# Window attention with softmax steps in halves, and the next image's convolutions placed in parts between row sums

## What was changed

In attention each of VectorE's two half additions is followed by a drain and the maximum of that half; GpSimd subtracts and multiplies in two halves, each with a semaphore step of its own; TensorE's transposes of windows 0 and 1 wait for the first half of the multiplication and those of 2 and 3 for the second. The exponential, the sum and the reciprocal stay whole. In the deformable stage the convolution parts of chunks 0 and 3 are cut as those of chunks 1 and 2 are: in chunk 0 the first piece comes after row sum 3 and the second after row sum 4, in chunk 3 after row sums 2 and 4. Chunks 1 and 2 keep their places.

```diff
--- before.py
+++ after.py
@@ -221,6 +221,13 @@
             store(NP - 1, 1)
             sp.wait_ge(s_st, 32 * NP)
 
+        def half(t, k):
+
+            return t.rearrange("p (g b x) m -> p b g x m", g=2, b=2)[:, k]
+
+        def half1(t, k):
+            return t.rearrange("p (g b x) -> p b g x", g=2, b=2)[:, k].unsqueeze(3).to_broadcast([P, 2, 8, TOK])
+
         def window_rows(p, s):
             return frame[:, p, 7 * s + 3:7 * s + 10, 3:59].rearrange("p i (w j) -> p w i j", j=7)
 
@@ -293,8 +300,8 @@
                 for w in range(4):
                     use = ("pT", (a, w))
                     free_bank(pe, v, m, use)
-                    if w == 0:
-                        pe.wait_ge(s_prob, BATCHES * m + a + 1)
+                    if w % 2 == 0:
+                        pe.wait_ge(s_prob, 2 * (BATCHES * m + a) + 1 + w // 2)
                     for r in range(4):
                         k = 16 * (r // 2) + 4 * w + 2 * (r % 2)
                         mm = pe.transpose(bank(v, use)[:, 128 * r:128 * r + 128], prob[:, a % 4, k:k + 2, :], ident[:])
@@ -381,7 +388,7 @@
                 ins.then_inc(s_act, 1)
 
             def exps(m, n):
-                act.wait_ge(s_sub, BATCHES * m + n + 1)
+                act.wait_ge(s_sub, 2 * (BATCHES * m + n + 1))
                 act.activation(prob[:, n % 4, :, 0:TOK], shifted[:], ACT.Exp).then_inc(s_exp, 1)
 
             def turned(v, m, a):
@@ -448,16 +455,17 @@
                 first, last = v == "first", v == "last"
                 for n in places(first, last):
                     if n < BATCHES:
-                        pool.wait_ge(s_max, BATCHES * m + n + 1)
-
                         if not (first and n == 0):
                             pool.wait_ge(s_exp, BATCHES * m + n)
-                        nc.gpsimd.tensor_tensor(shifted[:], score[:, n % 2], smax[:, n % 2].unsqueeze(2).to_broadcast([P, 32, TOK]),
-                                                ALU.subtract).then_inc(s_sub, 1)
+                        for k in range(2):
+                            pool.wait_ge(s_max, 2 * (BATCHES * m + n) + k + 1)
+                            nc.gpsimd.tensor_tensor(half(shifted[:], k), half(score[:, n % 2], k), half1(smax[:, n % 2], k),
+                                                    ALU.subtract).then_inc(s_sub, 1)
                     if n <= BATCHES and not (first and n == 0):
                         pool.wait_ge(s_sum, BATCHES * m + n)
-                        pr = prob[:, (n - 1) % 4, :, 0:TOK]
-                        nc.gpsimd.tensor_tensor(pr, pr, rsum[:, (n - 1) % 2].unsqueeze(2).to_broadcast([P, 32, TOK]), ALU.mult).then_inc(s_prob, 1)
+                        for k in range(2):
+                            pr = half(prob[:, (n - 1) % 4, :, 0:TOK], k)
+                            nc.gpsimd.tensor_tensor(pr, pr, half1(rsum[:, (n - 1) % 2], k), ALU.mult).then_inc(s_prob, 1)
                     if n == 4 and not first:
                         evacuated(pool, v, m, ("proj", -1))
                         turn_back(1 - p)
@@ -523,19 +531,20 @@
 
             def add_max(v, m, n):
                 if not (v == "first" and n < 2):
-                    dve.wait_ge(s_sub, BATCHES * m + n - 1)
+                    dve.wait_ge(s_sub, 2 * (BATCHES * m + n - 1))
                 for k in range(2):
                     dve.wait_ge(s_sc, 2 * (BATCHES * m + n) + k + 1)
                     dve.tensor_tensor(score[:, n % 2].rearrange("p (g b x) m -> p b g (x m)", g=2, b=2)[:, k], psS[:, 2 * k:2 * k + 2, 0:HEADS * TOK],
                                       table[:, 2 * (n // 2 == STEPS - 1) + n % 2].rearrange("p g (b w) h m -> p b g (w h m)", b=2)[:, k],
                                       ALU.add).then_inc(s_add, 1)
-                dve.drain()
-                dve.tensor_reduce(smax[:, n % 2], score[:, n % 2], AX.X, ALU.max).then_inc(s_max, 1)
+                    dve.drain()
+                    dve.tensor_reduce(smax[:, n % 2].rearrange("p (g b x) -> p b g x", g=2, b=2)[:, k], half(score[:, n % 2], k), AX.X,
+                                      ALU.max).then_inc(s_max, 1)
 
             def invert_sum(v, m, n):
                 dve.wait_ge(s_exp, BATCHES * m + n + 1)
                 if not (v == "first" and n < 2):
-                    dve.wait_ge(s_prob, BATCHES * m + n - 1)
+                    dve.wait_ge(s_prob, 2 * (BATCHES * m + n - 1))
                 dve.tensor_reduce(rsum[:, n % 2], prob[:, n % 4, :, 0:TOK], AX.X, ALU.add)
                 dve.drain()
                 dve.reciprocal(rsum[:, n % 2], rsum[:, n % 2]).then_inc(s_sum, 1)
@@ -832,6 +841,8 @@
                     mm = add(6, minus if j < R else ident, x[:, 0], x[:, 1], j == 0, j == T)
                 mm.then_inc(s_fin, 1)
 
+            CONV = ((3, 4), (2, 4), (1, 3), (2, 4))
+
             def spread_far(m):
                 pe.wait_ge(s_far, m + 1)
                 wait(pe, s_out, 2 * (CH * m + 1))
@@ -867,12 +878,10 @@
                                 pe.wait_ge(s_read, m + 1)
                             if r == 1 and not start:
                                 finish(CH * m if c else CH * m - CH, c - 1 if c else 3)
-                            if follows and c in (1, 2) and r in (3 - c, 5 - c):
-                                convolve(*ahead_of, first=(r == 3 - c), second=(r == 5 - c))
+                            if follows and r in CONV[c]:
+                                convolve(*ahead_of, first=(r == CONV[c][0]), second=(r == CONV[c][1]))
                             if r == 4 and c == 1:
                                 spread_far(m)
-                        if follows and c in (0, 3):
-                            convolve(*ahead_of)
 
             pairs(pe, body)
             finish(CH * (B - 1), 3)
```

## What the kernel has to compute

```python
# layer 1: 7x7 windows, 8 heads, 49 tokens, head size 8
attn = jnp.einsum('whnd,whmd->whnm', q, k)
attn = attn + rel_pos_bias + mask
attn = jax.nn.softmax(attn, axis=-1)
x = jnp.einsum('whnm,whmd->whnd', attn, v)
x = x @ proj_weight.T + proj_bias
# layer 2: offsets by a 3x3 convolution, bilinear samples there
offsets = lax.conv_general_dilated(x, kernel, ...) + bias
coords = clip(offs + grid)
mapped = vals_t + (vals_b - vals_t) * frac[..., 1]
# layer 3: grouped 1x1/3x3/1x1 branches; layer 4: nearest code of 256
```

## Where the time went without the edit

| | before |
|---|---|
| median of 3 runs | 6904.85 us (6892.25 to 6910.67) |
| profiled execution | 6856.35 us, span 6854.5 us |
| TensorE / VectorE busy in the span | 82% / 73% |
| ScalarE / GpSimd busy in the span | 52% / 39% |
| one subtraction / one multiplication on GpSimd | 2.822 / 2.864 us |
| one exponential on ScalarE | 1.553 us |
| one half addition / one maximum on VectorE | 0.960 / 1.786 us |
| sum / reciprocal of a batch on VectorE (about 805 us into the span) | 1.78 / 0.35 us |
| 16 transposes / 32 score matmuls of a batch there | 3.65 / 1.56 us |

### Its profile

The page is one execution under the profiler, slowest core; times in us unless marked ns, Lnnn a source line. Parts: engine busy times, 40 slices in busy tenths (PEclk is TensorE's granted clock), DMA queues, the critical chain, the costliest instruction groups (busy, mean ns, idle before and its releaser), DMA issues. The chain is left out here.

```text
span 6854.5 us, 240594 instructions
## 1 busy us (share of the span) xinstructions
PE 5640.0 (82%) x103779; PEld 3879.1 (57%) x103779; DVE 4973.8 (73%) x8502; ACT 3545.9 (52%) x5176; POOL 2704.7 (39%) x1572
## 2 busy tenths in 40 slices
PE   6888888888886889888998898887899968666665
PEld 4666666666664666666666666663555546333332
DVE  7888888888884777777777777778222245888887
ACT  5777777777775655665566556653332323111110
POOL 5766666676774111221121111210000000677777
PEclk9999999999998999999999999999999989666666
DMA  1101011010102232233222322227455555444443
GB/s 34 31 24 32 23 33 32 23 33 23 32 22 47 45 67 52 51 58 69 52 52 57 70 51 52 58 49 167 98 113 112 114 163 197 114 132 127 132 124 97
DMA packets 380025, 490.28 MB, mean 72 GB/s; under 512 B 295648, under 2 KB 331744, under 8 KB 360544
## 3 DMA queue, kind: packets, MB, share of 16 engines
q1 hardware_dynamic: 353376, 449.37, 27.9%
q0 software_dynamic: 25600, 25.74, 1.6%
HBM read 342.80 MB, written 132.11 MB: 69 GB/s over the span
## 5 line engine op out<-in xcount | busy, mean ns | idle before, releaser
L1890 POOL DMA_INDIRECT qu_code<-in_emb_t,qu_index x800 | 755.7, 945 | 1499.7 <-DVE qu_index L2016 1319.2
L1095 DVE TENSOR_TENSOR df_terms<-df_dxy,df_wt 128x1568 f32<-128x1568 f32 x512 | 1025.4, 2008 | 3.6
L455 POOL TENSOR_TENSOR at_shifted<-at_score,at_smax 128x1568 f32<-128x1568 f32 x256 | 722.4, 2822 | 624.8 <-DVE at_smax L533 622.0
L1001 POOL TENSOR_TENSOR df_dy<-df_xd 128x600 f32<-128x600 f32 x64 | 177.7, 2776 | 1960.5 <-PE df_ps L811 1921.2
L781 PE MATMUL df_ps<-df_xc,df_wc 64*64 64x392 f32 x9216 | 865.8, 499 | 83.0 <-issue 55.3
L300 PE MATMUL at_psR<-at_ident,at_prob 128*128 128x128 f32 x4096 | 582.9, 291 | 247.0 <-POOL at_prob L460 142.1
L810 PE MATMUL df_ps<-df_terms,df_minus 64*64 64x196 f32 x5120 | 618.3, 345 | 189.6 <-DVE df_rows L1104 164.2
L460 POOL TENSOR_TENSOR at_prob<-at_prob,at_rsum 128x1568 f32<-128x1568 f32 x256 | 733.1, 2864 | 1.1 <-DVE at_rsum L541 1.1
L300 PEld LDWEIGHTS at_psR<-at_ident,at_prob 128*128 128x128 f32 x4096 | 472.2, 148 | 320.4 <-ACT at_on L397 124.6
L781 PEld LDWEIGHTS df_ps<-df_xc,df_wc 64*64 64x64 f32 x9216 | 398.8, 134 | 445.9 <-issue 322.9
L912 ACT ACTIVATE df_u<-df_ps,df_bc 64x84 f32<-64x84 f32 (+3 forms) x768 | 259.5, 338 | 742.4 <-PE df_ps L781 705.8
(11 more groups left out here) (259 smaller groups left out, 12989.0 us busy)
## 6 DMA issues: line engine op xcount, KB each, us to landing
qu_z<-z SPq DMA_DIRECT2D x64, 1568.0 KB, 6.6
df_ahead<-x SPq DMA_DIRECT2D x64, 826.0 KB, 15.3
df_raw<-x SPq DMA_DIRECT2D x64, 826.0 KB, 10.9
br_x<-x SPq DMA_DIRECT2D x128, 392.0 KB, 5.4
z<-br_z SPq DMA_DIRECT2D x256, 196.0 KB
x<-at_frame SPq DMA_DIRECT2D x16, 1740.5 KB
at_xtok<-in_x SPq DMA_DIRECT2D x32, 784.0 KB, 8.2
x<-df_x2o SPq DMA_DIRECT2D x64, 392.0 KB, 4.0
```

Of the source, the lines that this page charges most:

```text
L455: nc.gpsimd.tensor_tensor(shifted[:], score[:, n % 2], smax[:, n % 2].unsqueeze(2).to_broadcast([P, 32, TOK]), ALU.subtract).then_inc(s_su ...
L1095: dve.tensor_tensor(terms[:, (5 * c + j) % 4].rearrange("p t (y x) -> p t y x", x=W), taps, wt[:, c % 2, 1].rearrange("p t (y x) -> p t y ...
L1890: pool.indirect_dma_start(out=code[0:rows, p, n, :], out_offset=None, in_=A["emb_t"], in_offset=bass.IndirectOffsetOnAxis(ap=index[0:rows, ...
```

## A guess before measuring

A ring of waits, no full engine, was taken to pace attention: 2.7 less 0.6 us in three batches, 0.7 a batch, 180 us, cut to 100. With 0 from the deformable stage: 6805 us, from 6730 to 6890.

## Timing with the edit

Run time went down by 1.1%.

| | before | after |
|---|---|---|
| timed the first time | 6905.6 us median of 4 (6892.3 to 6910.7) | 6823.6 us median of 4 (6818.4 to 6841.8) |
| ratio the first time | | 0.9894, 95% interval 0.9881 to 0.9908 |
| timed again | 6872.9 us median of 10 (6866.0 to 6880.9) | 6811.7 us median of 5 (6799.9 to 6826.8) |
| ratio again | | 0.9916, 95% interval 0.9902 to 0.9929 |
| profiled execution's span | 6854.5 us | 6822.9 us |

The kernel became faster by 82 us the first time, and by 61 us when both kernels were timed again beside the last three experiments. The profiled execution of the kernel before took 6856.4 us, some 50 us less than its timed ones of the first time, so the two traces differ by only 32 us.

The account below looks back on a forecast made before the run.

Parts of the forecast that it names:

- 100 us from attention: Attention: 180 us reckoned from the shorter cycle of waits, cut to a little over half, 100 us.
- nothing from the deformable stage: Deformable stage: all matmuls stay, TensorE is busy 2162 of 2470 us and its long stall stays; 0 us, 20 either way.
- the ring: Attention: waits among GpSimd, ScalarE, TensorE and VectorE set the pace, some 25 us for three batches, 8.4 us each.
- 0.2 foreseen: Attention: each further GpSimd instruction costs about 0.2 us, judged from 0.5 us for 168 elements beside 2.82 for 1568.
- 0.15 foreseen: Attention: a second maximum on VectorE costs some 0.15 us.
- 0.7 us each: Attention: net 2.7 less 0.6 us in three batches gives 0.7 us a batch, 180 us in all.
- 1.3 us from the subtraction: Attention: the subtraction's first half runs under the second addition and maximum, taking about 1.3 us out of the cycle.
- 1.4 us from the earlier transposes: Attention: TensorE's transposes start one half multiplication, 1.4 us, earlier.
- The strongest way to be slower: Attention: VectorE, 83% busy, sets the pace; extra drain and maximum cost 0.15 to 0.3 us a batch; about 6950 us; slower 0.07.

Follow-up runs that it names:

- the last three experiments: On another chip: 96 idle TensorE instructions on the kernel before, 6929.0 us; attention's halves with one TensorE wait a batch, 6848.6 us; the whole change again, 6811.7 us.

## Review

### Why the prediction was right in its total and wrong in its terms

The prediction was 6805 us, from 6730 to 6890, all of it from attention. The kernel took 6823.6 us (ratio 0.9894), so direction and range held. The sum behind it did not: it had 100 us from attention and nothing from the deformable stage, and both terms were off. That the total lies within 19 us of the forecast is in part luck: attention gave less than half of its term, and the deformable stage lost some 40 us and regained more, of which the prediction knew nothing.

These are the parts as the runs measured them. Each ratio is to the kernel before on the same chip. Stage times are from one trace each, and the deformable stage of the whole change differed by 24 us between two traces of it (2406 and 2382 us), so smaller differences of that column show nothing by themselves.

| what differs from the kernel before | kernel against before | attention, us | deformable, us |
|---|---|---|---|
| nothing | 1 | 2099 | 2413 |
| maximum and subtraction by halves | 0.9955 | 2079 | 2399 |
| multiplication by halves, transposes wait twice a batch | 1.0069 | 2101 | 2452 |
| both, TensorE waits once a batch | 0.9970 | 2076 | 2404 |
| both, transposes wait twice a batch, as in the change | 1.0013 | 2052 | 2456 |
| only 96 idle instructions on TensorE ahead of the deformable stage | 1.0077 | 2103 | 2468 |
| only the convolutions' places | 0.9962 | 2100 | 2400 |
| the whole change | 0.9916 | 2054 | 2382 |

**The main cause of the outcome.** Two gains and one loss. Attention's stage is 43 to 47 us shorter. Its second wait per batch makes TensorE's program 96 instructions longer. In the loop of the deformable stage TensorE has stalls in which it waits for no other engine (marked "issue" in the views). They sit at fixed places of its program, and the longer program moves them out of a convolution and into a row sum, which VectorE waits for. With the old places of the convolutions that costs 43 us there and left attention's part with no gain at all (1.0013); 96 idle instructions alone lengthened the stage by 55 us, and the same halves with one wait and no instruction more brought it back to 2404 us. With the new places the same shifted code takes 2382 to 2406 us instead of 2456, so the placement is what brings the gain home: 0.9916 for the whole against 1.0013 for attention's part alone, some 67 us.

**Right: what the ring is made of.** The prediction said that GpSimd waits for the maximum and TensorE for the probabilities, and that a half subtraction can run under the second addition and maximum. With the halves GpSimd's wait for the maximum fell from 360 to 207 us of the 1200 looked at. The costs of cutting were also right: 0.19 us for a subtraction (0.2 foreseen), 0.15 us for the maximum (0.15 foreseen).

**Wrong: 100 us for attention; it was 43 to 47.** The step that failed took a ring of waits as what sets the pace of all 256 batches, at 0.7 us each, discounted to 0.4. The stage got 0.17 to 0.18 us a batch. The time from one batch's inverted sum to the next, averaged over twelve image pairs from the middle of each trace, shows where:

| interval after batch | 0 | 1 | 2 | 3 | 4 | 5 | 6 | 7 | 8 | 9 | 10 | 11 | 12 | 13 | 14 | 15 |
|---|---|---|---|---|---|---|---|---|---|---|---|---|---|---|---|---|
| before, us | 7.2 | 7.4 | 6.6 | 7.0 | 12.7 | 7.9 | 7.6 | 7.9 | 7.6 | 7.9 | 7.9 | 9.9 | 5.7 | 12.1 | 9.9 | 6.8 |
| after, us | 5.9 | 7.5 | 6.4 | 7.1 | 12.5 | 8.1 | 7.0 | 8.1 | 7.0 | 8.1 | 7.6 | 9.4 | 6.0 | 11.6 | 10.3 | 7.1 |

Up to batch 10 the even intervals gain 0.2 to 1.3 us and the odd ones lose 0.1 to 0.2; the last five go either way. The odd intervals hold one more instruction pair of VectorE, the residual and its statistics, and there VectorE waits for no other engine. This is the timeline of VectorE in the kernel after; the columns are start, length, instruction:

```profile
816.39 0.51 DVE L557 TENSOR_TENSOR at_frame<-at_psR,at_frame 128x392 f32<-128x392 f32 x1
816.99 0.57 DVE L560 BATCH_NORM_STATS2 at_st<-at_frame 128x6 f32<-128x392 f32 x1
817.48 0.96 DVE L537 TENSOR_TENSOR at_score<-at_psS,at_table 128x784 f32<-128x784 f32 x1
818.52 0.97 DVE L541 TENSOR_REDUCE at_smax<-at_score 128x16 f32<-128x784 f32 x1
819.41 0.96 DVE L537 TENSOR_TENSOR at_score<-at_psS,at_table 128x784 f32<-128x784 f32 x1
820.47 0.97 DVE L541 TENSOR_REDUCE at_smax<-at_score 128x16 f32<-128x784 f32 x1
821.35 1.77 DVE L548 TENSOR_REDUCE at_rsum<-at_prob 128x32 f32<-128x1568 f32 x1
823.20 0.35 DVE L550 RECIPROCAL at_rsum<-at_rsum 128x32 f32<-128x32 f32 x1
823.47 0.91 DVE L537 TENSOR_TENSOR at_score<-at_psS,at_table 128x784 f32<-128x784 f32 x1
```

From 816.4 to 823.5 us no instruction waits for another engine: the interval takes the 7.1 us that VectorE's own work takes. VectorE was busy 84% of attention before and 86% after. The other limit is three intervals of each image pair, of 10 to 13 us, which a shorter softmax doesn't touch: after batch 4 VectorE waits for the store of the finished images (45.7 us in the 1200 before, 47.8 us after), and after batches 13 and 14 come the next pair's group norm, for whose coefficients ScalarE waited 39.9 us before and 43.7 us after, and the first scores behind it.

These are VectorE's longest waits over all of attention, the kernel before first:

```profile
DVE at_score L529 <- PE at_psS L286: 113.8, 74, 8.0
DVE at_st L501 <- DMA mv<-at_mv: 62.5, 11, 6.6
DVE at_frame L548 <- PE at_psR L323: 48.9, 17, 4.3
DVE at_st L501 <- PE at_psR L243: 30.6, 46, 1.7
...
DVE at_st L509 <- DMA mv<-at_mv: 74.4, 14, 5.6
DVE at_score L537 <- PE at_psS L293: 73.6, 37, 7.6
DVE at_frame L557 <- PE at_psR L330: 45.1, 16, 3.7
```

Sorted by interval, VectorE's waits in those three fell only from 190 to 185 us, and in the other thirteen from 76 to 11 us. The 76 us, in a stage of 2100, are about all that the halves could take from VectorE, and its second maxima cost 39 us of them (256 times 0.15). That leaves an estimate of 37 us, somewhat below the 43 to 47 measured, and it says that little is left to gain there from shorter waits. That VectorE's own work is the floor is read from the traces; no run shortened it.

**Wrong: each half had a value of its own.** The prediction took 1.3 us from the subtraction and 1.4 us from the earlier transposes as terms that add. The maximum and subtraction by halves alone shortened attention by 20 us; the multiplication by halves alone by nothing (2101 us against 2099). With both, but transposes that wait for the whole multiplication, it was 2076 us, and only with both and the early transposes 2052. An earlier start of the transposes is worth 24 us with the subtraction in halves, and nothing with it whole.

**Wrong: 0 us, 20 either way, for the deformable stage.** The argument was that the matmuls stay the same and TensorE is full. That was nearly so for the placement alone (13 us in the trace, 25 in timed runs). What it left out is that an edit in one stage can change the next one through the length of the program. The idle time of TensorE in the deformable stage shows it. These are lines of the waits view (total us, times, longest), for the kernel before; L781 is a convolution, L810 a row sum:

```profile
PE df_ps L810 <- DVE df_rows L1104: 165.0, 40, 6.3
PE df_ps L781 <- issue: 52.3, 29, 3.2
PE df_ps L810 <- issue: 34.8, 27, 4.2
```

and for the kernel before with 96 idle instructions ahead of the stage, where L812 and L813 are row sums:

```profile
PE df_ps L812 <- DVE df_rows L1106: 183.9, 48, 6.3
PE df_ps L813 <- issue: 63.3, 18, 4.5
PE df_ps L812 <- issue: 43.4, 19, 3.6
```

Before, 29 of the stalls fell in convolutions and cost 1.8 us each, and 27 short ones in row sums 1.3 us each. Shifted, nearly all fall in row sums, and they are fewer and longer: 18 cost 3.5 us each and 19 cost 2.3, and the waits for VectorE, which works on those sums, grow by 19 us. Most of it is one place of the loop: TensorE's instruction 35545, passed 14 times, took 21 us while it lay in a convolution and 56 us in a row sum. In all TensorE stood idle 269 us before and 309 us with the shift. The stage is 55 us longer; the remaining 14 us are in the matmuls' own busy time (2145 and 2159 us), at a mean granted clock of 0.95 and 0.94. In timed runs the kernel with the 96 instructions took 56 us more, about 15 of them the waits' own time ahead of the stage.

The Trainium skill, page "Runtime: NRT & Kernel Launch", section "Instruction fetch mechanics", says that each engine's instructions are streamed in blocks of 256 and that a taken branch to a target outside the current window forces a fetch before execution can go on. The compiled programs and the traces agree with this: in all nine traces, shifted or not, the two large stalls of the loop are at instructions 32985 and 35545, which are 2560 or ten times 256 apart, and in the kernel before a smaller one stands at 32729, one block of 256 earlier. The third stall, at the loop's first matmul, goes with the loop from instruction 31985 to 32081, which would fit the taken branch; no run tested that. The same section calls the cost of crossing a block boundary mostly hidden; here the stalls of this kind cost TensorE 88 us before and 109 us with the shift, in a stage of 2400.

**The strongest way to be slower, as the prediction had it,** was VectorE setting attention's pace, for about 6950 us. It does set it in the odd intervals up to batch 9, and there the change costs 0.1 to 0.2 us, about as foreseen; the even ones outweigh it. The kernel can lose by another way that the prediction did not name: with the multiplication by halves alone it took 1.0069 of the time, all of it in the deformable stage.

**What stays open.** Why the new places of the convolutions are worth 50 to 74 us with the shifted code and 13 us without it, by traces, was not taken apart. Only one shift, of 96 instructions, was tried, and no run had attention's halves and the new places without it. In the whole change the stalls are still in row sums (42.7 us for 16 and 37.4 us for 17), yet TensorE's idle time is 276 us against 302 us in attention's part alone, and its matmuls are busy 2106 us against 2154. Why the whole gained 82 us the first time and 61 us the second was not looked into either; the kernel before alone differed by 33 us between the two.

### What to carry to other kernels

A wait of one engine for another is worth its length only where no engine's own work fills the period: list the period of each batch or step apart, and in it the waits of the busiest engine. Here GpSimd's wait for the maximum was 30% of the time, but VectorE itself waited only 76 us outside three intervals of sixteen that a store, a group norm and the first scores held, and the stage gained 43 to 47. Halves of one step can be worth nothing until the step ahead of them is in halves too, so measure them together as well as apart. When a part that should help does nothing for the total, compare the stages that it didn't touch: instructions added to an engine's program move its stalls, and 96 idle ones cost this kernel 0.8% with no change in its work (0.2% the waits themselves).

### What the runs showed of the hardware that was not expected

- With 96 satisfied waits ahead of it, the deformable stage of unchanged source took 2468 us instead of 2413, and the kernel 6929.0 us instead of 6872.9 (1.0077, 1.0064 to 1.0091); the waits themselves took about 15 us of it.
- TensorE's two large stalls in the loop of the deformable stage lie at instructions 32985 and 35545 of its compiled program in all nine traces. The first is 332 matmuls after a given row sum in the four kernels without the shift, and 285 in the four with it. The second took 1.1 to 1.5 us a turn on average in a convolution and 2.7 to 4.0 us in a row sum.
- A further GpSimd instruction on 128 partitions costs 0.19 us (two of 784 elements take 3.01 us, one of 1568 takes 2.82), and a further maximum on VectorE 0.15 us.
